# Attention and a mixing network on eight cores: the last group of heads takes its queries by halves, weight copies move to GpSimd, the exact path is written shorter

**Profile.** The page is one execution under the profiler, slowest core; times in us unless marked ns, Lnnn a source line. Parts: engine busy times, 40 slices in busy tenths (PEclk is TensorE's granted clock), DMA queues, the critical chain, the costliest instruction groups (busy, mean ns, idle before and its releaser), DMA issues.

```text
span 49.1 us, 861 instructions; the slowest of 8 cores (47.8 to 49.1 us)
## 1 busy us (share of the span) xinstructions
PE 40.1 (82%) x314; PEld 18.9 (39%) x314; DVE 28.5 (58%) x91; ACT 33.5 (68%) x32; POOL 9.6 (20%) x21
## 2 busy tenths in 40 slices
PE   2999989959859999999999999989999994551000
PEld 2999658925552222232221181722222440440000
DVE  0049810999997999698999680064037008983000
ACT  0900086548999999999999999999999980000000
POOL 3965993000007940000000340000000000000000
PEclk9999999999999999999999999999999999999975
DMA  0271860000000000000000000000000000005100
GB/s 0 81 191 25 187 216 0 0 0 0 0 0 0 20 0 0 0 0 0 0 0 0 0 0 0 0 0 13 0 0 0 0 0 0 0 0 207 27 7 0
DMA packets 1158, 1.19 MB, mean 24 GB/s; under 512 B 256, under 2 KB 1024, under 8 KB 1152
## 3 DMA queue, kind: packets, MB, share of 16 engines
q1 hardware_dynamic: 1008, 1.11, 7.7%
q10 hardware_dynamic: 144, 0.01, 0.2%
HBM read 0.86 MB, written 0.26 MB: 23 GB/s over the span
## 4 chain that ended last, share of the span: by engine, by line
ACT 29%; PE 24%; DVE 17%; DMA 9%; issue 9%; SPq 2%; DVEq 0%
ACT probs L342 26%; PE bank L405 13%; DMA w_sb<-w_all 9%; PE bank L411 5%; PE bank L385 4%; DVE k_st L573 2%; DVE k_hi L562 2%; DVE q_st L573 2%; DVE o_T L696 2%; SPq L290 2%; DVE msa_T L701 2%; DVE q_pair L554 2%; DVE k_pair L566 2%; ACT gate L346 1%; DVE v_sb L652 1%
## 5 line engine op out<-in xcount | busy, mean ns | idle before, releaser
L342 ACT ACTIVATE probs<-bank 128x1536 f32<-128x1536 f32 (+1 forms) x21 | 27.4, 1489 | 0.1
L405 PE MATMUL bank<-probs,v_sb 128*32 128x512 f32 (+1 forms) x160 | 16.9, 517 | 0.0
L385 PE MATMUL bank<-q_st,k_st 32*128 32x512 f16 x60 | 7.8, 384 | 0.1
L446 PE MATMUL bank<-const-float32-0.0 128*128 128x128 f32 x30 | 6.1, 377 | 0.9 <-PEq L830 0.9
L385 PEld LDWEIGHTS bank<-q_st,k_st 32*128 32x128 f16 x60 | 1.9, 90 | 12.5 <-ACT probs L342 10.8
L446 PEld LDWEIGHTS bank<-const-float32-0.0 128*128 128x128 f32 x30 | 5.7, 286 | 1.0 <-issue 0.9
L405 PEld LDWEIGHTS bank<-probs,v_sb 128*32 128x32 f32 x160 | 3.5, 108 | 4.8 <-issue 3.2
L599 DVE STREAM_TRANSPOSE o_T<-bank 128x512 f32<-128x512 f32 x3 | 2.1, 716 | 3.5 <-PE bank L405 3.5
L312 ACT ACTIVATE w_first<-w_sb 128x128 f32<-128x128 f32 x2 | 0.5, 301 | 3.8 <-DMA w_sb<-w_all 3.8
L803 POOL TENSOR_TENSOR k_act<-k_relu 128x512 f32<-128x512 f32 x1 | 1.0, 1039 | 10.0 <-DVE k_relu L681 10.0
L617 DVE BATCH_NORM_STATS2 bn<-z_sb 128x6 f32<-128x128 f32 x4 | 1.0, 283 | 3.2 <-DMA z_sb<-z 3.2
(11 more groups left out here) (69 smaller groups left out, 47.4 us busy)
## 6 DMA issues: line engine op xcount, KB each, us to landing
w_sb<-w_all SPq DMA_DIRECT2D x1, 320.0 KB, 3.8
z_sb<-z SPq DMA_DIRECT2D x2, 128.0 KB, 2.4
out<-y_sb SPq DMA_DIRECT2D x2, 128.0 KB, 1.7
w_sb<-w_all SPq DMA_DIRECT2D x1, 128.0 KB, 4.7
row_sb<-rows SPq DMA_DIRECT2D x1, 128.0 KB, 3.7
col_sb<-cols ACTq DMA_DIRECT2D x1, 5.5 KB, 2.5
```

The source lines that it names most:

```text
L342: nc.scalar.activation(probs[:, at:at + TRIO, tokens], bank[:, first:first + TRIO, tokens], ACT.Exp, scale=EXP_SCALE, bias=-SHIFT).then_in ...
L385: mm = nc.tensor.matmul(bank[:, step_bank(m) + i, :], k_st[own, g, tile(kt)], q_st[own, g, :], start=True, stop=True)
L405: mm = nc.tensor.matmul(bank[CW * j:CW * (j + 1), at, 0:tokens.stop - tokens.start], v_sb[:, kt, GH * g + j, :], probs[:, slot(GH * u + j) ...
L446: nc.tensor.matmul(bank[:, A + i % 2, 0:P], zeros, zeros, start=True, stop=True)
```

**Starting point.**

| | us |
|---|---|
| time, median of 3 runs (50.12 to 54.39) | 50.57 |
| the profiled execution's own time | 50.85 |
| its span on the slowest core | 49.1 |
| spans of the 8 cores | 47.8 to 49.1 |
| TensorE busy | 40.1 (82%) |
| ScalarE busy | 33.5 (68%) |
| VectorE busy | 28.5 (58%) |
| GpSimd busy | 9.6 (20%) |
| last exponential ends | 40.33 |
| last product with v ends (line 405) | 41.02 |
| last store is issued (line 297) | 44.12 |
| decision on the exact path (`redo`, line 723) ends | 44.89 |

**Computes.**

```python
x = z;  xn = layernorm(x)
zn = layernorm(xn) * ln_w + ln_b
q, k, v = split(zn @ W_qkv + b_qkv)              # 16 heads of 8 features each
attn = softmax(einsum('bhqd,bhkd->bhqk', q, k) / sqrt(8))
msa = einsum('bhqk,bhkd->bhqd', attn, v)         # heads put side by side: 128 features
att = xn + msa @ W_proj + b_proj
x_prev = xn moved by one token
xr, xk = mu * xn + (1 - mu) * x_prev             # with mu_r and mu_k
ffn = sigmoid(xr @ W_r.T) * (square(relu(xk @ W_k.T)) @ W_v.T)
out = x + att + ffn
```

**Modification.**

- The scaled copies of the first weights (`first_weights`) are made by GpSimd, between its second `rstd` and its bias steps, and not by ScalarE. TensorE waits for each copy by itself.
- In the last group, a unit is no longer one tile of 128 keys with all 512 queries, but two tiles of keys with one half of the queries. Units 12 and 13 hold the first half of the queries, 14 and 15 the second.
- VectorE ends the first half of the queries (transposition, division, transposition back) on its own, and TensorE projects it behind the last products with v. ScalarE copies the projection out of PSUM, and GpSimd adds the rest to it. The first store waits for that.
- The second half is transposed back in two parts of 128 tokens, and VectorE adds two tiles in place of three parts.
- In the exact path, ScalarE has one exponential for each head in place of four; VectorE subtracts the maximum and makes the sum.

```diff
-    13: ("ffn_r",), 14: (8,), 15: ("ffn_v",), 16: (9,), 17: (10,), 18: (11,), 19: (12,), 20: (13, 14, 15),
+    13: ("ffn_r",), 14: (8,), 15: ("ffn_v",), 16: (9,), 17: (10,), 18: (11,), 19: (12,), 20: (13, 14, 15, "proj"),
...
-        Y_PARTS = ((B, range(HTILES)),) + tuple((B + 1 + n, range(t, t + 1)) for n, t in enumerate(range(HTILES, NT)))
-        COUNT_BANK = J
+        LAST_Y = tuple((B + n, t) for n, t in enumerate(range(HTILES, NT)))
+        COUNT_BANK = A
...
-        def pv_done(u, i=1):
-
-            last = max(u - (UNITS - NT), 0)
-            return u + 1 + last if u < UNITS - NT else UNITS - NT + 2 * last + i + 1
+        def last_group(u):
+            half_of, keys = divmod(u - (UNITS - NT), 2)
+            return half_of, range(2 * keys, 2 * keys + 2)
+
+        def pv_done(u):
+            return u + 1
...
             for i in range(2):
-                sp.wait_ge(s_y, (1, len(Y_PARTS))[i])
+                sp.wait_ge((s_y0, s_y)[i], (1, len(LAST_Y))[i])
                 sp.dma_start(out_tok[:, tiles_of(i), :], y_sb[:, tiles_of(i), :]).then_inc(s_store, 16)
...
             act.dma_start(col_sb[:, :], cols).then_inc(s_cols, 16)
-            act.wait_ge(s_w_qk, 16)
-            for x in range(2):
-                nc.scalar.activation(*first_weights(x), ACT.Copy, scale=GROW).then_inc(s_w_first, 1)
             act.wait_ge(s_cols, 16)
...
+            act.wait_ge(s_proj0, 1)
+            nc.scalar.activation(y_sb[:, tiles_of(0), :], bank[:, J, 0:HT], ACT.Copy).then_inc(s_y_copied, 1)
+
             again = again_if_needed(act)
             act.br_ne(again, 0, on_true="act_exact", on_false="act_done").branch_hint(skips_exact)
             with nc.body("act_exact", valid_engines=[mybir.EngineType.Activation]):
                 for e in range(H):
                     act.wait_ge(s_x_max, 2 * e + 2)
-                    for qt in range(NT):
-                        nc.scalar.activation(probs[:, qt, :], bank[:, XS + qt, :], ACT.Exp, scale=SCALE,
-                                             bias=x_bias[:, qt:qt + 1], accum_out=x_den[:, qt:qt + 1])\
-                            .then_inc(s_x_probs, 1)
+                    nc.scalar.activation(probs[:, 0:NT, :], probs[:, 0:NT, :], ACT.Exp, scale=SCALE).then_inc(s_x_probs, 1)
...
                     own = slice(CW * j, CW * (j + 1))
-                    mm = nc.tensor.matmul(bank[:, step_bank(m) + i, :], k_st[own, g, tile(kt)], q_st[own, g, :],
-                                          start=True, stop=True)
+                    if g < NG - 1:
+                        mm = nc.tensor.matmul(bank[:, step_bank(m) + i, :], k_st[own, g, tile(kt)], q_st[own, g, :],
+                                              start=True, stop=True)
+                for n in range(2):
+                    for i, t in enumerate(step_tiles(m)):
+                        u, j = divmod(t, GH)
+                        own = slice(CW * j, CW * (j + 1))
+                        if u >= UNITS - NT:
+                            half_of, keys = last_group(u)
+                            mm = nc.tensor.matmul(bank[:, step_bank(m) + i, half(n)], k_st[own, NG - 1, tile(keys[n])],
+                                                  q_st[own, NG - 1, half(half_of)], start=True, stop=True)
                 mm.then_inc(s_scores, 1)
...
-                    halves = ((O, slice(0, T)),)
+                    parts = ((O, kt, slice(0, T)),)
                 else:
-                    halves = tuple((LAST_PV[i], half(i)) for i in range(2))
-                for i, (at, tokens) in enumerate(halves):
+                    half_of, keys = last_group(u)
+                    parts = tuple((LAST_PV[half_of], kt, half(n)) for n, kt in enumerate(keys))
+                for n, (at, kt, columns) in enumerate(parts):
...
+                elif name == "proj":
+                    pe.wait_ge(s_msa_T, 1)
+                    by_tokens(J, msa_T, w_proj, range(HTILES), 0).then_inc(s_proj0, 1)
...
             def first_q(i):
                 pe.wait_ge(s_zn_T, i + 1)
+                pe.wait_ge(s_w_first, 1)
...
             def first_k(i):
                 pe.wait_ge(s_zn_T, i + 1)
+                pe.wait_ge(s_w_first, 2)
...
-            pe.wait_ge(s_w_first, 2)
...
-            for at, tiles in Y_PARTS:
-                pe.wait_ge(s_msa_T, tiles[0] // HTILES + 1)
-                by_tokens(at, msa_T, w_proj, tiles, 0).then_inc(s_proj, 1)
+            for n, (at, t) in enumerate(LAST_Y):
+                pe.wait_ge(s_msa_T, n + 2)
+                by_tokens(at, msa_T, w_proj, range(t, t + 1), 0).then_inc(s_proj, 1)
...
             last_turned(0)
             heads_normed(NG - 1, NG - 1, half_blocks(0))
+            turned_back(0, 0, HT)
             last_turned(1)
-            turned_back(0)
             heads_normed(NG - 1, NG, half_blocks(1))
-            turned_back(1)
+            turned_back(1, HT, HT + P)
+            turned_back(1, HT + P, T)
             dve.wait_ge(s_yp, 1)
-            for n, (at, tiles) in enumerate(Y_PARTS):
-                of = slice(tiles[0], tiles[-1] + 1)
+            for n, (at, t) in enumerate(LAST_Y):
                 dve.wait_ge(s_proj, n + 1)
-                nc.vector.tensor_tensor(y_sb[:, of, :].rearrange("p t d -> p (t d)"), bank[:, at, 0:len(tiles) * P],
-                                        y_part[:, of, :].rearrange("p t d -> p (t d)"), ALU.add).then_inc(s_y, 1)
+                nc.vector.tensor_tensor(y_sb[:, t, :], bank[:, at, 0:P], y_part[:, t, :], ALU.add).then_inc(s_y, 1)
...
                                         ALU.pow).then_inc(s_rs, 1)
+            pool.wait_ge(s_w_qk, 16)
+            for x in range(2):
+                nc.gpsimd.tensor_scalar(*first_weights(x), GROW, 0.0, ALU.mult, ALU.add).then_inc(s_w_first, 1)
             pool.wait_ge(s_cols, 16)
...
+            pool.wait_ge(s_y_copied, 1)
+            pool.wait_ge(s_yp, 1)
+            nc.gpsimd.tensor_tensor(y_sb[:, tiles_of(0), :], y_sb[:, tiles_of(0), :], y_part[:, tiles_of(0), :], ALU.add)\
+                .then_inc(s_y0, 1)
```

More of the change, by code:

```diff
@@ L134, in build @@
         x_max = sb("x_max", [P, NT])
-        x_bias = sb("x_bias", [P, NT])
         x_den = sb("x_den", [P, NT])
@@ L196, in build @@
         s_msa_T = sem("msa_T_halves_done")
-        s_proj = sem("proj_parts_done")
-        s_y = sem("y_parts_done")
+        s_proj0 = sem("proj_of_first_half_done")
+        s_proj = sem("proj_of_last_tiles_done")
+        s_y_copied = sem("proj_of_first_half_copied")
+        s_y0 = sem("y_of_first_half_done")
+        s_y = sem("y_of_last_tiles_done")
         s_store = sem("y_stored")
@@ L222, in build @@
         s_x_probs = sem("exact_probs_ready")
+        s_x_den = sem("exact_den_done")
         s_x_turned = sem("exact_probs_turned")
@@ L402, in times_v @@
                         pe.wait_ge(s_ffn, 1)
-                    pe.wait_ge(s_probs, probs_done(GH * u + GH - 1, i))
+                    pe.wait_ge(s_probs, probs_done(GH * u + GH - 1, n))
                     for j in range(GH):
-                        mm = nc.tensor.matmul(bank[CW * j:CW * (j + 1), at, 0:tokens.stop - tokens.start],
-                                              v_sb[:, kt, GH * g + j, :], probs[:, slot(GH * u + j), tokens],
+                        mm = nc.tensor.matmul(bank[CW * j:CW * (j + 1), at, 0:columns.stop - columns.start],
+                                              v_sb[:, kt, GH * g + j, :], probs[:, slot(GH * u + j), columns],
                                               start=kt == 0, stop=kt == NT - 1)
-                    mm.then_inc(s_pv, 1)
+                mm.then_inc(s_pv, 1)
             def project(w, i, at, to):
@@ L505, in _ @@
             with nc.body("pe_exact", valid_engines=[mybir.EngineType.PE]):
-                pe.wait_ge(s_y, len(Y_PARTS))
+                pe.wait_ge(s_y0, 1)
+                pe.wait_ge(s_y, len(LAST_Y))
                 for e in range(H):
@@ L523, in _ @@
                     mm.then_inc(s_x_scores, 1)
-                    pe.wait_ge(s_x_probs, NT * (e + 1))
+                    pe.wait_ge(s_x_probs, e + 1)
                     for qt in range(NT):
@@ L694, in last_turned, with turned_back @@
             def last_turned(i):
-                dve.wait_ge(s_pv, pv_done(UNITS - 1, i))
+                dve.wait_ge(s_pv, pv_done(UNITS - NT + 2 * i + 1))
                 nc.vector.transpose(o_T[:, (NG - 1) % 2, half_blocks(i), :].rearrange("p b c -> p (b c)"),
                                     bank[:, LAST_PV[i], 0:HT]).then_inc(s_o, 1)
-            def turned_back(i):
+            def turned_back(i, a, b):
                 dve.wait_ge(s_msa, NG + i)
-                nc.vector.transpose(msa_T[:, half(i)], msa[:, half_blocks(i), :].rearrange("p b c -> p (b c)"))\
+                nc.vector.transpose(msa_T[:, a:b], msa[:, a // CW:b // CW, :].rearrange("p b c -> p (b c)"))\
                     .then_inc(s_msa_T, 1)
@@ L740, in _ @@
                     dve.wait_ge(s_x_max, 2 * e + 1)
```

(7 more changed lines are left out.)

**Predicted.** TensorE and ScalarE were taken to run without gaps from the first query product to the end. Start 0.2 us plus tail 1.0 us made 1.2 us, less 0.1; from about 50.4 it predicted 49.4 us, range 48.8 to 50.3.

**After the run.** The edit saved 3.3% of the run time.

| | before | after |
|---|---|---|
| time, median of 10 runs | 50.62 us | 48.86 us |
| lowest | 50.12 us | 48.45 us |
| ratio after / before (95% interval) | | 0.9667 (0.9609 to 0.9725) |

The change makes the kernel faster by 3.3%, 1.7 us. Runs of both kernels in which some cores were slowed are in these medians but not in the ratio; without them the medians are 50.2 us before and 48.6 us after. In the profiled execution of after core 4 has a span of 49.6 us, over 2 us more than any other, and is left out of what follows. Core 7 is read here, the core that the rows of before show too. Its span fell from 49.1 to 46.2 us; on the seven cores without core 4 the spans are 46.2 to 47.0 us, before 47.8 to 49.1 us on all eight.

What follows compares the result with a forecast made beforehand.

Steps and rivals of the forecast that it cites:

- the side that was given the larger chance: Whole kernel: faster by over 2%, chance 0.53, against 0.41 for within 2% and 0.06 for slower by over 2%.
- the end follows the decision on the exact path: Kernel's end: SyncE waits 3.0 us there for TensorE's queue; the decision comes right behind the additions and moves with them.
- The step on the start: First query product, at 7.41 us before: ScalarE takes the turned half as soon as it is turned, gain about 0.2 us.
- GpSimd's copies: Start: about 0.35 us for each 128x128 copy of the first weights, the first done near 6.65 us.
- The step on the tail: After the products with v: earlier transposition, turning back and addition out of the chain, less smaller transpositions, gain 1.0 us.
- The second half's transposition: Tail on VectorE: starts at 41.05 us and not at 41.4, gain 0.35 us.
- The first half's turning back out of the chain: Tail: the first half's turning back hides under the last exponentials and leaves the chain, gain 0.33 us.
- The first half's addition out of VectorE: Tail: the first half's addition on VectorE leaves the chain, gain about 0.45 us.
- the split transposition: Tail: the two smaller transpositions back give up some 0.15 us.
- TensorE is full to the last product: End: products with v end at 41.02 us, TensorE is full, and the change adds no columns to them.
- the 0.1 us taken off for slower score steps: Score steps with six matmuls in place of three: 0.1 us taken off the gain.
- the first store: End: comes about 43.0 us, delays the second store by 0.3 us at most, hidden under SyncE's wait.

**Why the prediction was right in sign and size, and wrong in where the gain came from.**

The time, 48.86 us, lies in the range of 48.8 to 50.3 us, at its lower edge, and 3.3% faster is the side that was given the larger chance. That was luck. The forecast was a sum of start and tail, 1.2 us less 0.1 (taken from 50.4 this makes 49.3 us, and 49.4 was written), and these two together made the kernel slower: the changed kernel with the long exact path put back took 51.23 us against 50.57 us of before (ratio 1.012). A gain that the sum did not have, 2.5 us, covered a loss that it did not have either.

**The main cause of the gain: the exact path is shorter on ScalarE.** Alone, in the kernel before, the shorter path brought 50.57 down to 48.02 us (ratio 0.9499). The path is never run. It lies between ScalarE's branch at the end and the place that the branch goes to. With the long path ScalarE reaches the end of the program 2.8 to 3.5 us after the start of that branch, with the short one 0.5 us after it, and all other engines wait for it; SyncE's queue shows this as its last wait, 3.0 us on the core profiled, 0.2 us after. With the short path and each of its 16 exponentials written four times the kernel before took 47.96 us, with each written eight times, 128 in all, it took 50.48 us. Why ScalarE stands still there no row shows. The Trainium skill, "Runtime: NRT & Kernel Launch", section "Instruction fetch mechanics", says that a taken branch whose target lies outside the instruction window forces a fetch before the engine goes on, and that code comes in whole blocks. The step between 64 and 128, and the 2.8 to 3.5 us between ScalarE's branch and its next instruction, agree with that; that a fetch is what it waits for, and which block bound is crossed, no run here shows.

**The step that failed first: "the end follows the decision on the exact path", with its 3.0 us taken as fixed.** The prediction saw this wait of SyncE's queue, used it to hide the stores, and carried it over unchanged. It was the largest single thing behind the last exponential and belonged in the sum with a price, the more so as the diff shortened precisely the code that lies behind that decision. The name in the row, TensorE's queue, misled: in the same trace TensorE reports its end at 45.9 us and ScalarE at 48.8 us, and lengthening ScalarE's program alone brought the wait back in full.

**The step on the start: a gain of 0.2 us, from ScalarE free to take the turned half.** It was a loss. GpSimd's copies came out as put (0.64 us for both, against 0.35 us each) and ScalarE was free, but its table load of 1.28 us had moved from before 2.5 us to 5.90 us, behind the wait for the turned half. The first product starts at 7.81 to 8.56 us on the seven cores with spans of 46.2 to 47.0 us, before at 6.75 to 7.41 us, and the whole kernel follows. With the load let go early by an idle activation the changed kernel took 47.55 us (ratio 0.9364 in place of 0.9667); with the copies back on ScalarE 47.42 us (0.9366). So this part cost about 1.3 us. The 0.2 us of gain is not seen either once the load is early: the two kernels take the same time. It was read from a core whose weights came late, with the copies at 6.30 us; on the other seven cores of before they start at 5.09 to 6.06 us. The Trainium skill, "ScalarE: Activation LUTs", section "What ACT_TABLE_LOAD costs", states 1283 ns for the load, and the trace agrees with 1.28 us. For a switch to a different set of functions it adds some 1380 ns of drain; this is the first load of the kernel, the first activation starts at 7.20 us, 0.02 us behind it, and no drain is seen. The page before had the load in its rows, at the very line of the copies that the diff removes (`L312 ACT ACT_TABLE_LOAD`); the prediction moved the copies and forgot what came in front of them.

**The step on the tail: 1.0 us, measured 0.6 us** (with the short exact path and the copies on ScalarE, 48.02 us without the halves and 47.42 us with them). The parts, read on core 7 before and after. The second half's transposition starts 0.02 us behind the products and not 0.38 us: 0.36 us, as put. The first half's turning back out of the chain was put at 0.33 us and gave 0.20 us: from the start of the transposition to the start of the reciprocal it is 0.69 us with it between them (41.40 to 42.09) and still 0.49 us without it (41.51 to 42.00), so it had in part filled time that passes anyway. The first half's addition out of VectorE was put at 0.45 us, against 0.15 us for the split transposition; together they gave 0.05 us, not 0.30 us (from the reciprocal to the end of the last addition 2.00 us before and 1.95 us after). That addition ran while TensorE still projected the second half's tiles, and the chain of before went from the transposition back through the projection (43.05 us) to the additions of the last two tiles (43.57 us), past it. It never stood on the path.

**What held:** TensorE is full to the last product and the change adds no time to it; the 0.1 us taken off for slower score steps was not needed. The first half is turned back at 40.95 us on core 7, ahead of the last product's end at 41.49 us; the first store is issued about 43.3 us on core 7 and the second right behind it, and neither sets the end.

Together: -2.5 us for the exact path, -0.6 us for the halves and +1.3 us for the table load make -1.8 us, and -1.7 us were measured. The terms come from kernels that lead by single steps from before to after, so the sum has to close. A check that it does not force is the changed kernel with the long path: -0.6 and +1.3 us make +0.7 us, and 51.23 less 50.57 us is +0.66.

**What to carry to other kernels.**

Price the time behind the last piece of work as well: a wait there that no work explains can be changed by code that never runs. The name of the releaser is not enough to find the engine; the engines' own rows at the program's end show which one is late. When the first activation of ScalarE is moved or taken out, ask what the next one waits for, since the table load goes with it; an idle activation at the top cost nothing that the times show (ratio 0.9364 against 0.9366) and kept the load early. Before an operation is counted as saved, look whether the chain of waits passes through it, or beside it.

**What the runs showed of the hardware that was not expected.**

The length of a path that is not taken has a step in it: 16 or 64 plain activations in it take the same time (48.02 and 47.96 us), 128 take 2.5 us more (50.48 us). The trace puts the wait that this makes down to TensorE's queue, although ScalarE's program alone differs and ScalarE is the one that comes to the end of the program 2.8 to 3.6 us after the start of its branch, in place of 0.5 us. A transposition on VectorE and a reciprocal that reads its result start 0.49 us apart, with nothing between them, for a transposition of 0.45 us; another transposition put between them cost 0.20 us of its 0.40 us. Six score matmuls of 256 columns, three heads in rows of the array of their own and then the three again, took the same 0.35 us of the chain as three of 512.
